# Projections at the end of TensorE's steps, and expert rows weighted and added by TensorE in the last group

### Which function is being tuned?

```python
xn = layernorm(x)                                   # [1, 4096, 256]
# branch 1: a selective scan (512 channels, 16 states)
x_in, z = split(xn @ in_proj_w.T)
x_in = silu(causal_conv4(x_in) + conv_b)
delta_in, Bp, Cp = split(x_in @ x_proj_w.T)
delta = softplus(delta_in @ dt_proj_w.T + dt_proj_b)
h = exp(delta * A) * h + delta * B * x_in           # token by token
y = sum_over_states(h * C) + D * x_in
mamba = (y * silu(z)) @ out_proj_w.T
# branch 2: 8 experts, the best 2 of each token
comb = one_hot(top2(softmax(xn @ gate_w))) * top2_weights
ffn = sum_e comb[e] * (gelu(xn @ w1[e]) @ w2[e])
return x + mamba + ffn
```

### Which lines change?

Three things. The tables move projections: x and out a step earlier, B and C and the first delta a step earlier, while the steps of their consumers get tables of their own (TAPS_AT, BC_COPY_AT, LOG_AT, Z_COPY_AT, RESET_AT); the second logarithm is added in step 12 behind the scan instead of at the end of step 11; first_decay moves to step 14 in even chunks, reset_first to 14 in all. In TensorE's queue the projections now stand behind the blocks of their step. In the last group ScalarE writes two diagonal matrices a tile (the identity times the token's two weights), TensorE multiplies them with the two gathered rows into a PSUM bank, and VectorE adds that bank to the rest; each of these parts has its own lag, and the adds run one step later than before.

```diff
@@ -62,17 +62,22 @@
 H_STEP = [GS * g + kk for g in range(1, GROUPS - 1) for kk in CHUNK_EVEN + CHUNK_ODD]
 SLOT_AT = {step: slot for slot, step in enumerate(H_STEP)}
 
-X_AT = (1, 2, 3, 4)
-OUT_AT = 5
+X_AT = (0, 1, 2, 3)
+TAPS_AT = (1, 2, 3, 4)
+OUT_AT = 4
 ADD_X_AT = 6
 SILU_AT = 5
 SILU_Z_OUTER = 3
-BC_AT = 7
-DELTA_AT = (8, 10)
+BC_AT = 6
+BC_COPY_AT = 7
+DELTA_AT = (7, 10)
 SOFTPLUS_AT = (9, 11)
+LOG_AT = (9, 12)
 DX_AT = (10, 12)
-FIRST_AT = 13
+FIRST_AT = (14, 13)
+RESET_AT = 14
 Z_AT = (12, 13)
+Z_COPY_AT = (13, 14)
 
 CHOOSE_AT = 5
 SCATTER_AT = (7, 29)
@@ -189,6 +194,7 @@
         dtw_tmp = dx.rearrange("p a c t -> p (a c t)").rearrange("p (c j) -> p c j", c=CT)
         w1s_flat = w1s.rearrange("p r k f -> p (r k f)")
         hT_flat = hT.rearrange("p f n -> p (f n)")
+        mix_w = hT_flat.rearrange("p (b c n) -> p b c n", b=4, c=2)
         zeros = w1s_flat[:, 0:8 * D]
         stats = w1s_flat[:, 8 * D:8 * D + 6 * NT].rearrange("p (n k) -> p n k", k=6)
         mv = w1s_flat[:, 9 * D:9 * D + 2 * NT].rearrange("p (n k) -> p n k", k=2)
@@ -260,7 +266,7 @@
 
         pick_in = [sem(f"pick_in{i}") for i in range(4)]
         mix_in = [sem(f"mix_in{i}") for i in range(4)]
-        fin_half, fin_ready = sem("fin_half"), sem("fin_ready")
+        mix_w_ready, mix_sum, fin_ready = sem("mix_w_ready"), sem("mix_sum"), sem("fin_ready")
         fin_out = [sem(f"fin_out{i}") for i in range(4)]
 
         x_t = x.rearrange("(n p) d -> p n d", p=P)
@@ -388,7 +394,7 @@
                 for kk in range(GS):
                     ci, k = kk // STEPS, kk % STEPS
                     J = 2 * g + ci
-                    if k == BC_AT + 1 and not (last and ci == 1):
+                    if k == BC_COPY_AT + 1 and not (last and ci == 1):
                         store_bc(J + 1, 1 - ci)
                     if k == 0 and not (first and ci == 0):
                         load_c(J, ci, NQ - 1)
@@ -426,10 +432,10 @@
                         for e in range(E // 2, E):
                             load_w2(e)
                     if last:
-                        if kk >= 4:
-                            store_out(kk - 4)
-                        if kk < NT - TT:
-                            load_mix(kk)
+                        if kk >= 5:
+                            store_out(kk - 5)
+                        if 1 <= kk <= NT - TT:
+                            load_mix(kk - 1)
 
             def block_loads(slot):
 
@@ -455,7 +461,7 @@
             for g in range(1, GROUPS - 1):
                 body(g)
             body(GROUPS - 1, last=True)
-            for n in range(NT - 4, NT):
+            for n in range(NT - 5, NT):
                 store_out(n)
             for b in range(4):
                 sp.wait_ge(fin_out[b], 16 * NT // 4)
@@ -493,7 +499,7 @@
             def gather(n):
 
                 b = n % 4
-                wait(pool, fin_ready, n - 3)
+                wait(pool, mix_sum, n - 3)
                 for c in range(2):
                     nc.gpsimd.indirect_dma_start(
                         out=fin[:, 3 * b + 1 + c, :], out_offset=None, in_=yrows_d,
@@ -689,6 +695,15 @@
                 act.wait_ge(h_full, 2 * slot + hf + 3)
                 nc.scalar.activation(hT[:, 4 * hf:4 * hf + 4, :].rearrange("p f n -> p (f n)"),
                                      bank(slot, hf)[:], ACT.Gelu_apprx_tanh).then_inc(h_act, 1)
+
+            def make_mix_w(n):
+
+                if n == 0:
+                    act.wait_ge(y_full, SLOTS + 1)
+                wait(act, mix_sum, n - 3)
+                for c in range(2):
+                    ins = nc.scalar.activation(mix_w[:, n % 4, c, :], ident[:], ACT.Copy, scale=wgt[:, c, n:n + 1])
+                ins.then_inc(mix_w_ready, 1)
 
             def decay(g, kk):
 
@@ -746,15 +761,15 @@
                         nc.scalar.activation(small[3], small[3], ACT.Exp).then_inc(gap_exp, 1)
                     prep = not (last and ci == 1)
                     if prep:
-                        if k in X_AT:
-                            first_tap(J + 1, 1 - ci, X_AT.index(k))
-                        if k == BC_AT:
+                        if k in TAPS_AT:
+                            first_tap(J + 1, 1 - ci, TAPS_AT.index(k))
+                        if k == BC_COPY_AT:
                             copy_bc(J + 1)
                         if k in SOFTPLUS_AT:
                             softplus(J + 1, 1 - ci, SOFTPLUS_AT.index(k))
-                        if k in Z_AT:
-                            copy_z(J + 1, 1 - ci, Z_AT.index(k))
-                        if k == FIRST_AT:
+                        if k in Z_COPY_AT:
+                            copy_z(J + 1, 1 - ci, Z_COPY_AT.index(k))
+                        if k == FIRST_AT[ci]:
                             first_decay(J + 1, 1 - ci)
                     if k == SILU_AT:
                         if not (first or last):
@@ -766,6 +781,8 @@
                     if (first or last) and k == SILU_Z_OUTER:
                         silu_z(J, ci)
                         nc.scalar.preload_act_table_set("natural_log_exp_and_others")
+                    if last and kk >= 2:
+                        make_mix_w(kk - 2)
                     step = GS * g + kk
                     if step - 2 in SLOT_AT:
                         copy_y(SLOT_AT[step - 2])
@@ -783,6 +800,8 @@
             for g in range(1, GROUPS - 1):
                 body(g)
             body(GROUPS - 1, last=True)
+            for n in range(GS - 2, NT):
+                make_mix_w(n)
 
 
         @block.vector
@@ -938,12 +957,8 @@
                 else:
                     acc = xres[:, n % TT, :]
                     dve.wait_ge(pj_free, pj_index(NCH, PJ_OUT) + 1)
-                dve.wait_ge(pick_in[b], 32 * (n // 4 + 1))
-                nc.vector.scalar_tensor_tensor(out=acc, in0=fin[:, 3 * b + 1, :], scalar=wgt[:, 0, n:n + 1], in1=acc,
-                                               op0=ALU.mult, op1=ALU.add).then_inc(fin_half, 1)
-                dve.wait_ge(fin_half, n + 1)
-                nc.vector.scalar_tensor_tensor(out=acc, in0=fin[:, 3 * b + 2, :], scalar=wgt[:, 1, n:n + 1], in1=acc,
-                                               op0=ALU.mult, op1=ALU.add).then_inc(fin_ready, 1)
+                dve.wait_ge(mix_sum, n + 1)
+                nc.vector.tensor_tensor(acc, (m0, m1)[n % 2][:, 0:D], acc, ALU.add).then_inc(fin_ready, 1)
 
             def later_taps(J, par, c):
 
@@ -1004,6 +1019,8 @@
                         skip_term(g, (kk - 5) // STEPS, (kk // 4 - 1) % CT)
                     if k == ADD_X_AT and not at_zero:
                         add_x(J - 1)
+                    if prep and k == LOG_AT[1]:
+                        add_log(J + 1, 1 - ci, 1)
                     dve.wait_ge(scan_done, K + 1)
                     nc.vector.tensor_copy(carry[:, c, SQ * q:SQ * q + SQ],
                                           hs[:, kk % 2, :].rearrange("p (s t) -> p s t", s=SQ)[:, :, T - 1]
@@ -1026,16 +1043,16 @@
                         place()
                     if blocks and kk % 4 == 3:
                         skip_term(g, (kk - 7) // STEPS, (kk // 4 - 1) % CT)
-                    if prep and k in X_AT:
-                        later_taps(J + 1, 1 - ci, X_AT.index(k))
-                    if prep and k in SOFTPLUS_AT:
-                        add_log(J + 1, 1 - ci, SOFTPLUS_AT.index(k))
+                    if prep and k in TAPS_AT:
+                        later_taps(J + 1, 1 - ci, TAPS_AT.index(k))
+                    if prep and k == LOG_AT[0]:
+                        add_log(J + 1, 1 - ci, 0)
                     if prep and k in DX_AT:
                         make_dx(J + 1, 1 - ci, DX_AT.index(k))
-                    if prep and k == FIRST_AT:
+                    if prep and k == RESET_AT:
                         reset_first(J + 1, 1 - ci)
-                    if last and kk >= 3:
-                        add_experts(kk - 3)
+                    if last and kk >= 4:
+                        add_experts(kk - 4)
 
             body(0, first=True)
             for g in range(1, GROUPS - 1):
@@ -1043,7 +1060,7 @@
             body(GROUPS - 1, last=True)
             skip_term(GROUPS - 1, 1, CT - 1)
             add_x(NCH - 1)
-            for n in range(GS - 3, NT):
+            for n in range(GS - 4, NT):
                 add_experts(n)
 
 
@@ -1168,6 +1185,17 @@
                 ins.then_inc(sum_done, 1)
 
 
+
+            def mix_experts(n):
+
+                b = n % 4
+                pe.wait_ge(mix_w_ready, n + 1)
+                pe.wait_ge(pick_in[b], 32 * (n // 4 + 1))
+                wait(pe, fin_ready, n - 1)
+                for c in range(2):
+                    ins = nc.tensor.matmul((m0, m1)[n % 2][:, 0:D], mix_w[:, b, c, :], fin[:, 3 * b + 1 + c, :],
+                                           start=(c == 0), stop=(c == 1))
+                ins.then_inc(mix_sum, 1)
 
             def block_T(slot):
 
@@ -1263,6 +1291,14 @@
```

(21 more changed lines are left out.)

### Where does the old version spend its time?

How to read it: one execution, slowest core, us unless ns; L and a number is a source line. 1 busy time by engine, 2 the same in 40 slices (tenths; PEclk the granted TensorE clock), 3 DMA queues, 4 the chain that set the end, 5 groups by cost and what they waited for, 6 DMA issues and landing times.

```text
span 1455.4 us, 20660 instructions
## 1 busy us (share of the span) xinstructions
PE 1161.8 (80%) x6116; PEld 977.0 (67%) x6116; DVE 1225.1 (84%) x1399; ACT 980.7 (67%) x1917; POOL 1160.9 (80%) x1096
## 2 busy tenths in 40 slices
PE   5686657289988999889999899898998999756455
PEld 2574435177877787777788788777787778645343
DVE  5379877688888989799979888898979898787997
ACT  1552353377888888787888788888978888543321
POOL 2234767788898998888889999898989898686874
PEclk9987878699999999999999999999999999887687
DMA  9744412734637363554436373626354554534432
GB/s 317 269 163 158 165 67 77 278 116 142 204 105 236 116 216 96 181 163 158 166 125 221 103 234 111 228 93 231 115 184 156 155 186 122 183 104 161 126 105 76
DMA packets 105548, 233.26 MB, mean 160 GB/s; under 512 B 14944, under 2 KB 62560, under 8 KB 103136
## 3 DMA queue, kind: packets, MB, share of 16 engines
q1 hardware_dynamic: 94000, 211.37, 43.6%
q0 software_dynamic: 6144, 16.79, 3.5%
q10 hardware_dynamic: 5296, 3.79, 0.9%
HBM read 190.75 MB, written 41.16 MB: 159 GB/s over the span
## 4 chain that ended last, share of the span: by engine, by line
DVE 33%; PE 33%; ACT 16%; issue 7%; DMA 6%; POOL 3%; ACTq 1%; SPq 1%; DVEq 0%; POOLq 0%
DVE hs L1000 16%; PE m L1193 13%; DVE prod L1018 6%; ACT hs L701 5%; PE m L1205 4%; PE pj L1130 4%; PE ysum L1166 4%; DVE dx L952 3%; PE pj L1119 3%; DMA yrows_d<-xs 3%; ACT L778 3%; DVE w1s L942 2%; ACT hT L690 2%; PE pj L1138 2%; ACT delta L657 1%
## 5 line engine op out<-in xcount | busy, mean ns | idle before, releaser
L521 POOL TENSOR_TENSOR u<-dx,bc 128x1024 f32<-128x1024 f32 (+1 forms) x256 | 592.0, 2312 | 171.1 <-DVE hs L1000 130.5
L1000 DVE TENSOR_TENSOR_SCAN hs<-hs,u 128x1024 f32<-128x1024 f32 x256 | 586.5, 2291 | 42.0 <-ACT hs L701 25.5
L701 ACT ACTIVATE hs<-delta,a_neg 128x256 f32<-128x256 f32 x1024 | 425.8, 465 | 174.9 <-DVE prod L1018 173.7
L1018 DVE TENSOR_TENSOR prod<-hs,bc 128x1024 f32<-128x1024 f32 x256 | 311.6, 1217 | 7.1 <-DMA bc<-bc_d 7.0
L1193 PEld LDWEIGHTS m<-xsT,w1s 128*128 128x128 f32 x2304 | 268.8, 193 | 8.8 <-issue 4.9
L1193 PE MATMUL m<-xsT,w1s 128*128 128x128 f32 x2304 | 271.4, 276 | 0.0
L1166 PE MATMUL ysum<-prod,ident 128*128 128x256 f32 x480 | 159.8, 494 | 136.7 <-DVE gz L929 84.0
L1205 PE MATMUL m<-w2s,hT 128*128 x1152 | 260.4, 379 | 0.0
L545 POOL TENSOR_TENSOR half<-prod 128x512 f32<-128x512 f32 x196 | 250.0, 1276 | 0.0
L1205 PEld LDWEIGHTS m<-w2s,hT 128*128 128x128 f32 x1152 | 217.3, 190 | 29.2
L1166 PEld LDWEIGHTS ysum<-prod,ident 128*128 128x128 f32 x480 | 115.3, 249 | 174.4 <-issue 90.0
(11 more groups left out here) (122 smaller groups left out, 1221.8 us busy)
## 6 DMA issues: line engine op xcount, KB each, us to landing
w1s<-w SPq DMA_DIRECT2D x147, 512.0 KB, 4.8
bc<-bc_d SPq DMA_DIRECT2D x128, 512.0 KB, 5.8
rows_d<-w1s SPq DMA_DIRECT2D x10, 1024.0 KB, 13.0
xs<-rows_d SPq DMA_DIRECT2D x74, 128.0 KB, 2.8
yrows_d<-xs SPq DMA_DIRECT2D x72, 128.0 KB, 4.6
w2s<-w SPq DMA_DIRECT2D x8, 1024.0 KB, 9.0
w2s<-x SPq DMA_DIRECT2D x8, 512.0 KB, 12.8
xnT_d<-w2s SPq DMA_DIRECT2D x16, 256.0 KB, 5.4
```

The source lines that it names most:

```text
L521: ins = nc.gpsimd.tensor_tensor(u[:, kk % 2, 0:states * T].rearrange("p (s t) -> p s t", s=states), dx[:, ci, c, :].unsqueeze(1).broadcast ...
L701: ins = nc.scalar.activation(hs[:, kk % 2, s * T:(s + 1) * T], delta[:, ci, c, :], ACT.Exp, scale=a_neg[:, c, SQ * q + s:SQ * q + s + 1])
L1000: nc.vector.tensor_tensor_scan(hs[:, kk % 2, :], hs[:, kk % 2, :], u[:, kk % 2, :], 0.0, ALU.mult, ALU.add).then_inc(scan_done, 1)
L1018: nc.vector.tensor_tensor(prod[:, kk % 2, :], hs[:, kk % 2, :], bc[:, 1, SQ * q:SQ * q + SQ, :].rearrange("p s t -> p (s t)"), ALU.mult).t ...
```

### How long did it take before?

| | us |
|---|---|
| median of 3 runs | 1463.95 (1455.46 to 1464.42) |
| the profiled execution's own time | 1457.45 |
| its span, first to last instruction | 1455.4 |
| TensorE busy | 1161.8 (80%) |
| VectorE busy | 1225.1 (84%) |
| GpSimd busy | 1160.9 (80%) |
| ScalarE busy | 980.7 (67%) |

### What happened to the run time?

The kernel now needs 2.9% less time.

The changed kernel takes 1418.11 us (median of 4 runs, 1411.2 to 1422.3), the kernel before 1460.95 (1455.46 to 1464.42): ratio 0.9705, 95% interval 0.965 to 0.9761. The forecast was 1412, with a range of 1387 to 1440. Its profiled execution took 1411.2 us (span 1409.1), against 1457.45 (span 1455.4) before: 46 us less, as summed. (It was the fastest of the four; the medians are 43 us apart.) But the 46 us are made up otherwise than forecast.

What follows compares the result with a forecast made beforehand. No single bound in the middle, TensorE and GpSimd busy 164.0 and 166.2 of 180 us; the last group's bound passes to GpSimd. Gains 32 + 2 + 3 + 9 = 46 us off 1457.45 give 1411.5, forecast 1412, range 1387 to 1440.

Steps and rivals of the forecast that it cites:

- the middle groups: Groups 1 to 6, 12 chunks: 32 us off, plus 2 us for the first middle group's longer tap waits.
- the first group: First group: waits for a_first and the taps shrink, 3 us off, between 0 and 8.
- VectorE's wait for the logarithm falls under 5; GpSimd's waits for the scan under 30.: Signs, 400 to 1200 us: VectorE's logarithm wait from 45.9 us to under 5, GpSimd's scan waits from 64.8 to under 30.
- Odd chunk: -3.4 us.: Middle odd chunks: 3.50 us of GpSimd's wait won, 1.55 kept, plus 1.83 us of tap waits gone.
- Even chunk: TensorE has room ... -2.0 us.: Middle even chunks: 3.5 and 0.3 us won, 1.8 given back to later first_decay, -2.0 us in all.
- Its 1.75 us for a_first: Even chunks: GpSimd's edge waits 1.75 us because first_decay moved to step 14, behind the GELUs of step 13.
- x_proj at the end of step 0 costs nothing; the taps' 1.83 us go.: Middle chunks: earlier x_proj(0) costs nothing unless xnT lands later; x_proj ahead of its tap removes 1.83 us in odd chunks.
- The last group, "-9.2 us": Last group with its end: 8.4 us less up to the last u, 4.7 less before the last scan, 3.9 more after.
- The bound passes to GpSimd, 5.4 us: Last group: VectorE's step falls to about 4.3 us, so GpSimd's u, edge and gathers set 5.4 us a step.
- The end, forecast at +3.9: Behind the last scan: sums start later, +2.5 us, and the final adds take longer, +1.4 us.
- TensorE takes the middle back: Rival, chance 0.16: TensorE too full, odd chunks keep nothing, even ones 1 us; 20 us off, 1437 us.
- xnT: Rival, chance 0.05: x_proj(0) waits for xnT's later landing, 14 chunks lose up to 5.8 us each, 1493 us.

Runs made afterwards that it cites:

- e10: Changed kernel without the early part, with the second logarithm added behind the product of step 11 again: 1388.09 us, ratio 0.9524.
- e5: e4 with the transposes of block_T written six times over in step 12 of even chunks: 1402.39 us, ratio 0.9617.
- e4: Changed kernel with the product dx made from the sum in PSUM, plus a copy to delta: 1406.95 us, ratio 0.9639.
- e9: Changed kernel without the early part, with dx made from PSUM plus a copy to delta: 1407.16 us, ratio 0.9641.
- the early part: x_proj, out_proj, bc_proj and first delta_proj moved to the end of the step before; changed kernel without this: 1396.11 us, ratio 0.9561.
- e1: Changed kernel without the mixing, VectorE weighting and adding expert rows again, new order kept: 1417.65 us, ratio 0.9699.
- e2: Kernel before with only the last group's mixing added, old order kept: 1450.19 us, ratio 0.9927.

### Why was the prediction right in its total, and where it was wrong?

The total is right in part by luck: the middle groups won 11 us less than forecast, the last group with the end 10 more, and the first group's 6 more went against a longer head.

- **"VectorE's wait for the logarithm falls under 5; GpSimd's waits for the scan under 30."** 6.4 and 32.6, both slightly short. The softplus that I put 3.4 us earlier came so: with the sum left in step 11 the wait is 1.37 us for 4.91 (e10). But I gave the gain to two edits, and the move of the sum is not needed for it. The 45.9 us that I called the largest single wait are VectorE's largest; GpSimd's for the scan was 64.8.
- **"Odd chunk: -3.4 us."** 81.5 became 78.5 in groups 4 to 6, near in size but by luck. The 1.83 us of the taps did not go; in group 5 they stand as before:

```profile
998.30 1.52 DVE L967 SCALAR_TENSOR_TENSOR dx<-pj,cw,dx 128x256 f32<-128x256 f32 x3 [1.83 <-ACT dx L637]
```

Up to step 10 that chunk is half a us behind the one before. From step 10 to 15 it wins 4.9 us where I had 3.50, and in the last step it gives 1.4 back where I had 1.95.
- **"Even chunk: TensorE has room ... -2.0 us."** The step that failed, from group 4 on. Its 1.75 us for a_first was 5.31. My sum has nothing for TensorE's stall in front of z_proj, as if it went; where dx was stretched to 3.60 us it stayed as it was before (2.99 us, 2.97 before), at a lower clock (3.78 us for 2.00), and first_decay now stood behind it. Where dx took 0.73 us the stall went and the chunk won 3.8 us (group 3, 78.7 to 74.9). e5 shows the clock as a cause of 1.7 us of the wait, and e4 against e9 that the early part costs little without the stretch. Taking the stretch away by itself could not be tried: it went with the copy (e4 gained, e9 lost).
- **"x_proj at the end of step 0 costs nothing; the taps' 1.83 us go."** Wrong in sign: the early part costs 22 us (1418.1 against 1396.1). I looked at who waits for x_proj, and neither at what it waits for nor at dx, which then falls on GpSimd's `u`.
- **The last group, "-9.2 us".** 19.4. "The bound passes to GpSimd, 5.4 us" holds (5.4 or 5.6 in all but one of these steps): from the fourth step's `u` to the last it took 153.3 us (156.2 forecast), and the last scan began 2.8 us after it (2.7 forecast). The first three steps gave 2.7 us that I had left out. The end, forecast at +3.9, came to -0.8: 2.9 us of that because I had carried over sums of 3.04 us and an out_proj of 5.39 at low clock (1.89 and 3.69 now), the rest because the sums started 1.8 us late for 2.5 and the adds cost 0.2 more for 1.4. The last rows of the changed kernel:

```profile
1388.13 2.36 POOL L527 TENSOR_TENSOR u<-dx,bc 128x1024 f32<-128x1024 f32 x1
...
1390.94 2.30 DVE L1015 TENSOR_TENSOR_SCAN hs<-hs,u 128x1024 f32<-128x1024 f32 x1 [1.45 <-POOL u L544]
...
1396.36 1.89 PE L1183 MATMUL ysum<-prod,ident 128*128 128x256 f32 x8
1399.38 3.69 PE L1164 MATMUL pj<-w_out,gz 128*128 128x256 f32 x16 [1.13 <-DVE gz L948]
1403.11 0.69 DVE L979 TENSOR_TENSOR xres<-pj,xres 128x512 f32<-128x512 f32 x1 [3.88 <-PE pj L1164]
```

- **The cause I gave the last group.** I gave its whole gain to the mixing. It is the mixing's only when nothing else lifts it to GpSimd's floor: in the changed kernel the order had done so already, and the mixing adds nothing that the medians show (e1).
- **The rivals.** "TensorE takes the middle back" was near in its number (20 us off the middle, 23 measured) but not in its condition: TensorE wasn't full (91% busy), it stood still with blocks behind it. xnT did not come to pass: 5.0 us of waits for it in 750.

### What carries over to other kernels?

Ask of every moved instruction both who waits for it and what it now waits for, and on which queue it then stands. A wait of 2 us on the engine with the most work behind it can cost more than a longer one elsewhere: in e9 TensorE's 2.1 us, with a lower clock behind them, outweighed a dx that was 4.8 us shorter. Look up in the rows before whether a wait that you see after is new. A shift of 0.4 us can decide whether two instructions collide, and the collision costs more than the shift. Where two edits relieve the same group of steps, look for the floor that the third engine sets: the gains don't add. And try the parts of a change singly even when the whole is a gain: here one part of it cost 22 us.

### What was unexpected of the hardware?

- With the same stall of 2.1 us on TensorE the granted clock stayed at 1.00 in one chunk and was 0.76 in another; eight matmuls took 2.00 or 3.46 us. With ten useless transposes in the stall they took 2.00 us in every middle group.
- VectorE's product of two SBUF operands took 0.73 us where it started 0.8 us ahead of GpSimd's `u`, 3.60 us where it started 0.02 us behind it, and up to 6.2 us elsewhere (e2); with one operand in PSUM 0.69 us in the mean of 20. Yet taking the stretch away gained 11 us in one order and lost 11 in another.
